# An end phase of its own for the last two attention units, with other banks, engines and order

## The diff under test

From phase 32 on, each engine runs a written-out sequence instead of the phase code. The transposed scores of units 30 and 31 take turns over four banks, the two `t_bank` and the two `s_bank`. The projections of units 28 to 31 write `qk_bank` and `misc_bank` in turn and no longer `o_bank`. VectorE copies `oT_bank` of units 29 and 30 and the transposed attention of unit 29, which ScalarE did; ScalarE keeps the copies of unit 31 and `copy_attnT` of unit 30. For units 30 and 31, VectorE applies gamma and beta in two operations of its own (`scale`, `shift`) in place of `standardise` on VectorE and two operations on GpSimd. TensorE's order changes: the maxima of unit 31 are transposed after two transposed scores of unit 30 and before the projection of unit 28, and the last half of the products with the values (`probs_v(31, 1)`) comes ahead of the projection of unit 30. `store_y` stores units from the new semaphore where VectorE wrote them.

```diff
-LAST_PHASE = UNITS + 4
+LAST, TAIL_BANKS = UNITS - 1, 4
+TAIL_UNITS, DVE_FROM = range(LAST - 3, UNITS), LAST - 1
...
+        tail_banks = t_bank + s_bank
...
+        def place_of(u, kv):
+            n = KV * (u - LAST + 1) + kv
+            return t_bank[kv % 2] if n < 0 else tail_banks[n % TAIL_BANKS]
+        def out_bank(u):
+            return (qk_bank, misc_bank)[u % 2] if u in TAIL_UNITS else o_bank
...
+            def store_y(u):
+                if u >= DVE_FROM:
+                    sp.wait_ge(tail_done, u - DVE_FROM + 1)
+                else:
+                    sp.wait_ge(affine_step, 2 * (u + 1))
+                sp.dma_start(out[u - BATCH], x_sb[:, u - BATCH]).then_inc(y_left, 16)
...
+            def tail():
+                split_max(LAST)
+                affine(LAST - 4)
+                inverse_deviation(LAST - 3)
+                add_bias(LAST - 2)
+                affine(LAST - 3)
+                add_bias(LAST - 1)
+                inverse_deviation(LAST - 2)
+                add_bias(LAST)
+                affine(LAST - 2)
+                inverse_deviation(LAST - 1)
+                inverse_deviation(LAST)
-            for t in range(LAST_PHASE + 1):
+            for t in range(UNITS):
+            tail()
...
-            for t in range(LAST_PHASE + 1):
+            for t in range(UNITS):
+            for u in (LAST - 1, LAST):
+                for kv in range(KV):
+                    exp(u, kv)
+            copy_attnT(LAST - 1)
+            copy_oT(LAST)
+            copy_attnT(LAST)
...
+            def copy_oT(u):
+                dve.wait_ge(oT_ready, u + 1)
+                dve.wait_ge(o_ready, u)
+                nc.vector.tensor_copy(oT_sb[:], oT_bank[:]).then_inc(oT_copied, 1)
+            def copy_attnT(u):
+                dve.wait_ge(attnT_ready, u + 1)
+                dve.wait_ge(proj_ready, u)
+                nc.vector.tensor_copy(attnT[:], o_bank[:, 0:D].rearrange("p (k l) -> p k l", k=KT)).then_inc(attnT_copied, 1)
+            def row(u):
+                return xT_sb[:, u % 2].rearrange("p k l -> p (k l)")
+            def scale(u):
+                dve.wait_ge(norm_step, NORM_STEPS * u + 3)
+                dve.wait_ge(q_projected, 2 * UNITS)
+                nc.vector.scalar_tensor_tensor(row(u), z[:], mean_var[:, 0:1], rows_sb[:, u // BATCH, 1],
+                                               ALU.subtract, ALU.mult).then_inc(norm_step, 1)
+            def shift(u):
+                dve.wait_ge(norm_step, NORM_STEPS * (u + 1))
+                dve.wait_ge(rstd_step, 2 * (u + 1))
+                dve.wait_ge(x_bo_ready, u + 1)
+                nc.vector.scalar_tensor_tensor(x_sb[:, u % BATCH], row(u), rstd[:, 0:1], rows_sb[:, u // BATCH, 2],
+                                               ALU.mult, ALU.add).then_inc(tail_done, 1)
+            def tail():
+                negate_max(LAST)
+                add_input(LAST - 3)
+                moments(LAST - 3)
+                copy_oT(LAST - 2)
+                standardise(LAST - 3)
+                normalise(LAST - 2)
+                copy_oT(LAST - 1)
+                copy_attnT(LAST - 2)
+                normalise(LAST - 1)
+                add_input(LAST - 2)
+                moments(LAST - 2)
+                standardise(LAST - 2)
+                normalise(LAST)
+                add_input(LAST - 1)
+                moments(LAST - 1)
+                scale(LAST - 1)
+                add_input(LAST)
+                shift(LAST - 1)
+                moments(LAST)
+                scale(LAST)
+                shift(LAST)
-            for t in range(LAST_PHASE + 1):
+            for t in range(UNITS):
+            tail()
...
                 if n == 1:
 
                     pe.wait_ge(head_q_split, 1)
-                need(pe, exp_done, n - 1)
-                mm = nc.tensor.matmul(t_bank[kv % 2][:], k_stack[0:STACK_ROWS, r, kv],
+                turn, bank = n - KV * (LAST - 1), place_of(u, kv)
+                if turn < 2:
+                    need(pe, exp_done, n - 1)
+                elif turn < TAIL_BANKS:
+
+                    pe.wait_ge(max_done, KV * LAST + KV - TAIL_BANKS + 1 + turn)
+                else:
+                    pe.wait_ge(exp_done, n - TAIL_BANKS + 1)
+                mm = nc.tensor.matmul(bank[:], k_stack[0:STACK_ROWS, r, kv],
                                       q_stack[0:STACK_ROWS, r, GROUP * kv:GROUP * (kv + 1)],
                                       start=True, stop=not masked)
                 if masked:
-                    mm = nc.tensor.matmul(t_bank[kv % 2][:].rearrange("p (g l) -> p g l", g=GROUP),
+                    mm = nc.tensor.matmul(bank[:].rearrange("p (g l) -> p g l", g=GROUP),
                                           mask_sb[:, u % BATCH], identf[:].unsqueeze(1).broadcast_to([P, GROUP, L]),
                                           start=False, stop=True)
                 mm.then_inc(scoresT_ready, 1)
...
             def transpose_o(u):
                 pe.wait_ge(oT_copied, u + 1)
 
-                need(pe, norm_step, NORM_STEPS * (u - 1) + 1)
+                if u - 1 in TAIL_UNITS:
+                    pe.wait_ge(attnT_copied, u)
+                else:
+                    need(pe, norm_step, NORM_STEPS * (u - 1) + 1)
                 pe.wait_ge(k_read, 2 * projected(K_PLAN, O_BANK_PHASES + 1, 0))
                 for g in range(GROUP):
                     mm = nc.tensor.transpose(o_bank[:, g * P:(g + 1) * P], oT_sb[:, g * L:(g + 1) * L], identf[:])
...
 
             def project_out(u):
                 pe.wait_ge(attnT_copied, u + 1)
+                if u in TAIL_UNITS:
+
+                    pe.wait_ge(q_read, q_reads(UNITS))
+                    pe.wait_ge(max_negated, UNITS)
+                    pe.wait_ge(norm_step, NORM_STEPS * (u - 2) + 1)
                 if u == 0:
                     pe.wait_ge(wo_loaded, 16)
                 for k in range(KT):
-                    mm = nc.tensor.matmul(o_bank[:, 0:D], attnT[:, k], wo_sb[:, u // BATCH, k],
+                    mm = nc.tensor.matmul(out_bank(u)[:, 0:D], attnT[:, k], wo_sb[:, u // BATCH, k],
                                           start=(k == 0), stop=(k == KT - 1))
                 mm.then_inc(proj_ready, 1)
 
...
+            def tail(masked):
+                def pair(u, kv):
+                    scoresT(u, kv, masked)
+                    scoresT(u, kv + 1, masked)
+                u = LAST - 1
+                pair(u, 0)
+                transpose_max(LAST)
+                pair(u, 2)
+                pair(u, 4)
+                project_out(LAST - 3)
+                scoresT(u, 6, masked)
+                probs_v(LAST - 2, 1)
+                scoresT(u, 7, masked)
+                probs_v(u, 0)
+                transpose_o(LAST - 2)
+                u = LAST
+                pair(u, 0)
+                pair(u, 2)
+                probs_v(LAST - 1, 1)
+                pair(u, 4)
+                transpose_attn(LAST - 2)
+                pair(u, 6)
+                probs_v(u, 0)
+                transpose_o(LAST - 1)
+                project_out(LAST - 2)
+                transpose_attn(LAST - 1)
+                probs_v(u, 1)
+                project_out(LAST - 1)
+                transpose_o(u)
+                transpose_attn(u)
+                project_out(u)
-                for t in range(LAST_PHASE + 1):
+                for t in range(UNITS):
+                tail(False)
-                for t in range(LAST_PHASE + 1):
+                for t in range(UNITS):
+                tail(True)
...
```

More of the change, by code:

```diff
@@ L216, in cross_attention @@
         yT_copied = sem("yT_copied")
+        tail_scaled = sem("tail_scaled")
+        tail_done = sem("tail_done")
         y_left = sem("y_left")
@@ L324, in phase @@
                         load_x_t(n)
[L325 to L328, removed]
+                if live(t - 5) and not first_layer(t - 5):
+                    store_y(t - 5)
                 if t == ROWS_PHASE:
@@ L345, in _ @@
             head()
-            for t in range(LAST_PHASE + 1):
+            for t in range(UNITS):
                 phase(t)
+            load_max(LAST)
+            for u in range(TAIL_UNITS[0] - 1, UNITS):
+                store_y(u)
             sp.wait_ge(y_left, 16 * BATCH)
@@ L467, in exp @@
                     need(act, oT_ready, u - 1)
-                nc.scalar.activation(probs[:, u % 2, kv], t_bank[kv % 2][:], ACT.Exp).then_inc(exp_done, 1)
+                nc.scalar.activation(probs[:, u % 2, kv], place_of(u, kv)[:], ACT.Exp).then_inc(exp_done, 1)
             def read_q(u, k, bank):
@@ L588, in add_input @@
                 need(dve, norm_step, NORM_STEPS * u)
-                nc.vector.tensor_tensor(z[:], o_bank[:, 0:D], x_bo[:, u % 2], ALU.add).then_inc(norm_step, 1)
+                nc.vector.tensor_tensor(z[:], out_bank(u)[:, 0:D], x_bo[:, u % 2], ALU.add).then_inc(norm_step, 1)
             def moments(u):
```

## The program it belongs to

```python
def _gqa_forward(hidden_state, encoder_hidden_state, encoder_attention_mask, Wq, bq, Wk, bk, Wv, bv, Wo, bo, gamma, beta):
    q = hidden_state @ Wq + bq
    k = encoder_hidden_state @ Wk + bk
    v = encoder_hidden_state @ Wv + bv
    q = q.reshape(b, l, KVH, GROUPS, HD).transpose(0, 2, 3, 1, 4)
    k = k.reshape(b, s, KVH, HD).transpose(0, 2, 1, 3)
    v = v.reshape(b, s, KVH, HD).transpose(0, 2, 1, 3)
    scores = jnp.einsum('bkgld,bksd->bkgls', q, k) * scale
    scores = scores + encoder_attention_mask[:, :, None, :, :]
    attn = jax.nn.softmax(scores, axis=-1)
    out = jnp.einsum('bkgls,bksd->bkgld', attn, v)
    out = out.transpose(0, 3, 1, 2, 4).reshape(b, l, H)
    x = out @ Wo + bo + hidden_state
    return (x - mu) * jax.lax.rsqrt(var + EPS) * gamma + beta
```

## Where the time went without the edit

| | |
|---|---|
| median of 3 runs | 340.81 us (340.58 to 341.62) |
| the profiled execution's own time | 341.28 us |
| its span | 339.4 us |
| PE (TensorE) busy | 306.6 us, 90% |
| DVE (VectorE) busy | 249.8 us, 74% |
| ACT (ScalarE) busy | 215.1 us, 63% |
| POOL (GpSimd) busy | 228.6 us, 67% |
| PE busy from 312 to 318 us, 318 to 323 us, 323 to 328 us | 5.33, 4.47, 4.55 us |
| PE busy from 328 to 333 us, 333 to 339.4 us | 2.89, 0.00 us |
| ACT busy from 312 to 318 us, 318 to 323 us, 323 to 328 us | 4.71, 3.05, 3.21 us |
| granted clock of PE from 295 to 333 us | 1.00 |

### Its profile

How to read it: one execution, slowest core, us unless ns; L and a number is a source line. 1 busy time by engine, 2 the same in 40 slices (tenths; PEclk the granted TensorE clock), 3 DMA queues, 4 the chain that set the end, 5 groups by cost and what they waited for, 6 DMA issues and landing times.

```text
span 339.4 us, 8002 instructions
## 1 busy us (share of the span) xinstructions
PE 306.6 (90%) x2720; PEld 205.4 (61%) x2720; DVE 249.8 (74%) x530; ACT 215.1 (63%) x496; POOL 228.6 (67%) x447
## 2 busy tenths in 40 slices
PE   4484849999999999999999999999999999999971
PEld 4473727666676666676666666666666666554221
DVE  6632645678877887888888888888888888887332
ACT  3112217767776777777777777777777777666650
POOL 7026553767787777868777777777777777655544
PEclk9777678999999999999999999999999999999998
DMA  6816677768454566443544444434445455420101
GB/s 179 238 52 172 175 233 192 201 164 237 127 164 126 161 180 180 120 122 74 131 115 116 112 109 109 115 100 138 130 133 133 127 133 135 127 64 18 36 16 36
DMA packets 38346, 44.40 MB, mean 131 GB/s; under 512 B 12192, under 2 KB 32288, under 8 KB 36000
## 3 DMA queue, kind: packets, MB, share of 16 engines
q1 hardware_dynamic: 35744, 42.51, 46.2%
q10 hardware_dynamic: 2560, 1.35, 1.4%
HBM read 33.10 MB, written 9.96 MB: 127 GB/s over the span
## 4 chain that ended last, share of the span: by engine, by line
PE 79%; DMA 8%; POOL 3%; issue 2%; SPq 2%; DVE 2%; ACT 2%; POOLq 0%; ACTq 0%; DVEq 0%
PE oT_bank L819 17%; PE s_bank L708 16%; PE t_bank L728 15%; PE o_bank L845 8%; PE qk_bank L740 7%; PE o_bank L831 4%; DMA q_stack<-max_parts 4%; PE o_bank L837 3%; DMA q_scratch<-q_parts 3%; PE misc_bank L803 2%; DMA xT_sb<-x_t 2%; PE misc_bank L754 1%; PE qk_bank L854 1%; PE misc_bank L747 1%; DVE row_max L564 1%
## 5 line engine op out<-in xcount | busy, mean ns | idle before, releaser
L564 DVE TENSOR_REDUCE row_max<-s_bank 128x4 f32<-128x512 f32 x256 | 168.3, 682 | 60.0 <-PE s_bank L708 59.6
L468 ACT ACTIVATE probs<-t_bank 128x512 f32<-128x512 f32 x256 | 151.0, 603 | 70.8 <-PE t_bank L728 68.9
L708 PE MATMUL s_bank<-k_stack,q_stack 72*128 72x128 bf16 x1024 | 100.8, 222 | 4.0 <-DMA k_stack<-k_scratch 2.3
L708 PEld LDWEIGHTS s_bank<-k_stack,q_stack 72*128 72x128 bf16 x1024 | 76.4, 99 | 44.7 <-DVE row_max L564 29.6
L728 PE MATMUL t_bank<-q_stack,k_stack 75*128 75x512 bf16 x256 | 98.0, 385 | 5.4 <-DMA q_stack<-max_parts 4.3
L819 PE MATMUL oT_bank<-probs,v_ones 128*32 128x512 f32 x512 | 73.4, 600 | 0.0
L359 POOL TENSOR_TENSOR q_rest<-qT,q_parts 128x256 f32<-128x256 f32 (+1 forms) x32 | 21.2, 663 | 49.0 <-ACT q_parts L481 40.3
L740 PE MATMUL qk_bank<-xT_sb,wq_sb 128*128 128x128 f32 x240 | 38.7, 287 | 0.0
L740 PEld LDWEIGHTS qk_bank<-xT_sb,wq_sb 128*128 128x128 f32 x240 | 37.6, 204 | 1.3
L845 PE MATMUL o_bank<-wo_sb,attnT 128*128 128x256 f32 x128 | 33.3, 382 | 0.7 <-ACT attnT L503 0.7
L728 PEld LDWEIGHTS t_bank<-q_stack,k_stack 75*128 75x128 bf16 x256 | 24.8, 98 | 9.7 <-DMA q_stack<-max_parts 5.0
(11 more groups left out here) (82 smaller groups left out, 368.6 us busy)
## 6 DMA issues: line engine op xcount, KB each, us to landing
q_stack<-q_scratch SPq DMA_DIRECT2D x32, 576.0 KB
q_scratch<-q_parts SPq DMA_DIRECT2D x32, 192.0 KB, 3.5
k_stack<-k_scratch SPq DMA_DIRECT2D x90, 48.0 KB
result<-x_sb SPq DMA_DIRECT2D x16, 128.0 KB, 3.9
k_scratch<-k_parts SPq DMA_DIRECT2D x16, 96.0 KB, 4.4
mask_sb<-mask ACTq DMA_DIRECT2D x2, 512.0 KB, 5.5
xT_sb<-x_t SPq DMA_DIRECT2D x2, 512.0 KB, 5.2
cT_sb<-c_t SPq DMA_DIRECT2D x2, 512.0 KB, 4.8
```

The costliest lines, as they stand in the source:

```text
L468: nc.scalar.activation(probs[:, u % 2, kv], t_bank[kv % 2][:], ACT.Exp).then_inc(exp_done, 1)
L564: nc.vector.tensor_reduce(row_max[:, u % 2, GROUP * kv:GROUP * (kv + 1)], s_bank[kv % 2][:].rearrange("p (g s) -> p g s", g=GROUP), AX.X, ...
L708: mm = nc.tensor.matmul(s_bank[kv % 2][:, g * S:(g + 1) * S], q_stack[0:TERM_ROWS, r, GROUP * kv + g], k_stack[0:TERM_ROWS, r, kv], start= ...
```

## Timing with the edit

The kernel now needs 0.91% less time.

The changed kernel takes 338.1 us (336.77 to 339.11, five runs) against 340.81 us (340.54 to 341.62). The ratio is 0.9909, with a 95% interval of 0.9887 to 0.9931: faster by 0.9%, or 2.7 us, a small gain but clear of the noise. Its profiled execution took 338.1 us with a span of 336.2 us.

The account below looks back on a forecast made before the run. The prediction took one chain in the last 27 us, from unit 31's maxima through TensorE to the last store, as the bound. Gains of 0.5 + 1.1 + 1.6 - 0.45 = 2.75 us gave 338.1 us, range 337.0 to 339.5 us.

Parts of the forecast that it names:

- TensorE packed: From unit 31's first transposed score to its output's transpose: TensorE takes 9.0 us with gaps instead of 10.1, saving 1.1 us.
- The earlier maxima: Unit 31's maxima transposed before unit 28's projection: DMA lands about 0.6 us earlier, first transposed score about 318.8 us, gain 0.5 us.
- The affine steps: After the deviation: one VectorE operation of about 0.45 us replaces one VectorE and two GpSimd operations, 1.6 us less.
- Unit 30's shift: In VectorE's order between the last addition and the last moments: `shift(30)` costs 0.45 us more.
- The way to the other side: VectorE waits for unit 28's deviation, delaying copies and three value passes by over 1 us each: 341.9 us; chance of slower 0.03.

## Looking back

### Why the prediction was right, and which of its steps missed

The forecast of 338.1 us was met by the median. I measure the end of the kernel from the start of the last row maximum on VectorE, with which the unchanged phases end. It got 2.69 us shorter, from 27.38 to 24.69 us, against a forecast of 2.75 us. The mechanism was right in its main part, but that the sum came so close is luck: its terms were off and balanced each other.

- **The main cause.** In the stretch from unit 31's first transposed score to the transpose of its output, TensorE was idle for 1.64 of 10.09 us before and for 0.04 of 8.04 us after. The stretch got 2.05 us shorter, of the 2.69 us in all: 1.60 us of waits gone and 0.45 us less busy time. I had forecast 1.1 us there, so this term was mis-sized. The mechanism (TensorE packed) was right, but I had counted its work at 8.6 us, with gaps 9.0 us, from rows of instructions that begin after a wait. Behind other work the same instructions took less: 0.86 to 1.06 us for a projection taken at 1.13 us, 0.99 us for a pass over the values taken at 1.04 us.
- **What that stretch needs.** Four banks in place of two, and the new order of the engines; put in one after the other, banks first, they bring about half each. With only the affine steps changed it took 10.15 us. With four banks, the output banks and VectorE's copies too, but TensorE, VectorE and GpSimd in the order of the old phases, it took 9.11 us: the wait for an exponential (0.47 us) was gone, the waits for ScalarE's copies (0.26 and 0.72 us) stayed. The new order filled those: 8.04 us. The new order with two banks took 9.65 us in the stretch, and there unit 31 also began 2.57 us later, of which about 1.2 us go to a fall of TensorE's clock; that kernel took 341.58 us, and the whole gain was gone. So neither part is worth a fixed sum: it depends on the other. VectorE's copies bring nothing in the new order (back on ScalarE, the end moved by 0.11 us). The output banks were in both kernels with four banks, and their share is not shown.
- **The earlier maxima.** I had forecast 0.5 us from transposing the maxima ahead of a projection, with their DMA 0.6 us earlier. The DMA was issued 0.29 us earlier after the last row maximum (3.83 against 4.12 us), and unit 31 started only 0.06 us earlier (7.21 against 7.27 us). With the 3.09 us that the DMA took before, it would have landed at 318.43 us (an estimate), and TensorE came at 318.72 us, because it had stood from 316.21 to 317.07 us for the new 0.70 us copy on VectorE. I had named 318.8 us for this start; that it came out as 318.72 us is luck, as this execution reached the last row maximum 0.51 us sooner.
- **The affine steps.** Two GpSimd operations and one on VectorE became one behind the deviation: 1.49 us less, forecast 1.6 us. Unit 30's shift, priced at 0.45 us, cost 0.27 us. Two costs were not in the sum: the first deviation step beside `scale` (0.51 instead of 0.22 us, 0.28 us on the path), and 0.58 us more from the last write to the end of the span. Nor was a gain of 0.22 us, as the transpose of unit 31's output took 0.45 us behind other work and 0.67 us behind a wait. Put back on GpSimd, the affine steps cost 0.99 us of the end (25.68 us, time 339.31 us). Made alone in the kernel before, they finished the last write 1.17 us sooner but the end only 0.52 us sooner (ratio 0.9978, 0.9954 to 1.0001).
- **The way to the other side.** I had named VectorE's wait for unit 28's deviation as what could turn the gain into a loss. In the changed kernel VectorE waited 0.88 us for it, and TensorE, which comes late to what follows, did not stand for it. With TensorE's order alone put back the loss was there: VectorE waited 2.74 us, TensorE 2.19 us, and the kernel took 343.58 us, 0.8% more than before the change. That the wait makes all of this loss is not shown, since the trace is of the fastest execution (341.09 us).

What stays open is the last store. From the last write to the end of the span it took 2.26 and 2.10 us in the two traces where GpSimd wrote last, and 2.40 to 3.02 us in the six where VectorE did. The difference is in the DMA itself: from issue to landing it took 1.8 and 1.7 us in the two traces and 2.0 to 2.5 us in the six, and what is left is 0.4 to 0.5 us in all eight. The writer is not shown to be the cause: unit 30's store, also written by VectorE in those six, landed in 1.7 us each time. The 0.58 us may be chance in part.

### What to carry to other kernels

When a pipeline drains, look for the engine that should be the only limit and count its idle time in the last full stretch: 1.60 us fewer waits went with 2.05 us less time here, since work behind a wait also took longer in the trace (1.13 us against 0.86 to 1.06 us for a projection). Engines that run in order have to be reordered together: one engine's old order with the others' new one took 0.8% longer than no change at all. Compare two traces from a common mark behind the unchanged part, here the last row maximum, and price packed work by instructions that followed other work, not by ones that followed a wait.

### What the runs showed of the hardware

TensorE's granted clock fell to half in the end phase of two kernels while TensorE still had work. The same projection ran at both levels. With the transposed scores on two banks the clock was 0.93 from 312 to 314 us and 0.50 from 314 to 316 us, after stretches with TensorE busy for 2.53 of 3.00 and 1.60 of 2.00 us, and a projection took 1.71 us instead of 0.86 us. With four banks and the order of the old phases on all three engines it was 0.52 from 331 us on, after 1.28 and 0.84 busy us in two stretches of 2.00 us, and the last projection took 2.09 us instead of 1.15 us. It did not fall everywhere that TensorE idled: in the changed kernel it was 1.00 in a stretch with 2.01 busy of 3.43 us, and with TensorE's order alone put back it stayed at 1.00 from 317 to 319 us, where TensorE was busy for 0.20 us of 2.00, and from 319 to 321 us. So a gap can cost about a microsecond beyond its own length, or not. The two levels are those (1.2 and 2.4 GHz) that the Trainium skill gives in "TensorE: Matmul & The Clock Gate", section "Part 1: The HAM clock gate"; the granted 0.50 is the lower one.

VectorE and GpSimd can slow each other where they overlap. GpSimd's step on 128x1 elements took 0.51 us beside VectorE's `scale` and 0.22 us without it. VectorE's `normed` (unit 28's in the changed kernel) took 0.81 us where it overlapped GpSimd's bias addition `x_bo` (0.73 us) and 0.41 us alone. The Trainium skill, in "SBUF — State Buffer", section "Who interferes with whom", says that VectorE instructions with two SBUF inputs, and `tensor_scalar` in its two-port modes, contend with GpSimd for a shared pair of ports. These rows agree: `scale` has two SBUF inputs and `normed` is a `tensor_scalar`, though no row shows the mode it ran in.
